# A 17-tap convolution in a graph layer: two of its three filter groups go from split operands to plain fp32 products

## The chip, the cores and the metric

The kernel runs on the 8 NeuronCores of one Trainium2 chip, four to a die, each core with its own 4 of the 32 batches and with no word between them. The metric is the device time of the slowest core in microseconds (us), start to end of one execution. Engines are named as the profile names them: PE is TensorE's matmul, PEld its weight load, DVE is VectorE, ACT is ScalarE, POOL is GpSimd, SP is SyncE.

## The reference, cut to what matters

One layer on x of shape (32, 256, 128) and an adjacency mask; `h` below is `relu(layernorm(x))`, and the result is `x + layer(h, adj)`.

```python
xc = transpose(h)                                   # channels first
c  = relu(bn1(conv1d(xc, conv1_w)))                 # 1 tap
c  = bn2(conv1d(c, conv2_w, pad=8))                 # 17 taps, 128 -> 128 channels
x_conv = transpose(relu(c + xc))
s  = h @ w_se.T + b_se                              # 3 values a node
A  = exp(-dist(s)) * adj
x_nmp = A @ relu(h @ w_msg.T + b_msg)
gi = concat(x_conv, x_nmp) @ w_ih.T + b_ih
gh = h @ w_hh.T + b_hh
r, z = sigmoid(gi_r + gh_r), sigmoid(gi_z + gh_z)
out = (1 - z) * tanh(gi_n + r * gh_n) + z * h
```

All inputs are fp32.

## The kernel before, in words

It is one straight program for each engine, with semaphores between them; each engine works through its own list in the order in which it is written, and there is no scheduler. A core holds 4 x 256 = 1024 tokens in two halves of 512, with 128 channels on the partitions.

**Front.** x arrives in four DMAs, VectorE and ScalarE normalise it, TensorE transposes it (L630), ScalarE writes `h`. TensorE then makes conv1 (L635) and the messages with the 3-value embedding (L641, L647).

**The 17-tap filter** is computed by a fast-filter scheme over four phases of the node index (slots of `c1`). Instead of 17 taps on all 1024 columns, it multiplies sums of tap weights (`w2_sum`) and single taps (`w2_raw`) with differences of the phases (`dif0`, `dif_ab`, `dif_cd`) and differences of these (`pair_ab`, `pair_cd`), each product 128 x 128 by 256 columns. There are three groups:

- group one: pairs (0,0), (0,1) and own (0), 5 + 4 + 5 = 14 products, already plain fp32 (`plain_group`, L620);
- group two: own (1), pairs (1,0), (1,1), 5 + 5 + 4 = 14 products;
- group three: own (2), pairs (2,0), (2,1), 4 + 4 + 4 = 12 products.

Groups two and three are made of split operands (`split_group`, L615). An operand is a high part in the type fp32r (rounded on writing) and a low part, the rest. A product is then three fp32r matmuls: high by high, high weight by low data, low weight by high data. ScalarE writes the high parts with `activation(Copy)` (`wa_hi`, `xa_hi`, `wb_hi`, `xb_hi`: eight instructions, L351 to L366), VectorE the low parts with a subtraction in the helper `low` (L426, eight instructions for these groups; it also makes `wg_lo` of the gate weights).

**TensorE's order around the change**: group one, `hidden_n` for both halves (the hidden part of the n gate, split operands), wait for `gn_act`, group two, `distances` (L664), group three, `aggregate` (L620, message by mask), the hidden parts of the r and z gates, then the gates proper from `agg_hi`, `agg_lo`, `xc` (named the gates below). Group two's own sum lies in PSUM bank 0, where `hidden_n(0)` was written, hence the wait for ScalarE's copy `ghn` (L372). ScalarE's order: embeddings `se`, high parts of group two, messages, high parts of group three, `p_own` (L368), `ghn` twice, two of four `factor` copies, the gate weights' high part, exponentials (L310), `agg_hi` (L385). VectorE's order: differences, low parts of group two, transpose of the features (L536), a low part of group three, two `factor` copies (L542), the other low parts of group three, `p_sum` (L553), `base` (L558), own and pair sums (L564, L571), mask products (L430), `wg_lo`, `xc_lo` (L582), own and pair sum of group three, `agg_lo` (L588). GpSimd makes the distance features from `se` in some 20 small operations (L249 to L267), then `half_h` and `res`.

Of the kernel before, what the change touches and what calls it, by code (L numbers as in the profile page):

```python
# [4 lines left out]
P = 128  # L5
# [13 lines left out]
QB = CORE_B * QN  # L19


TAPS = 17
STEP = CORE_B
PAD = 2 * STEP
UP, UC = QB + 6 * STEP, QB + 4 * STEP

N_SUMS = 20
S01, S23, S0123, S02, S13 = (slice(4 * k, 4 * k + 4) for k in range(5))
NW1, NW2 = 13, 12

MSGW = P + 4
FEAT = 32
# [17 lines left out]
def gnn_layer(nc, x_tok, x_chan, mask_t, first, bias_row, w2, wg, out):  # L50
    f32, f32r = mybir.dt.float32, mybir.dt.float32r
    ALU, ACT = mybir.AluOpType, mybir.ActivationFunctionType
    ctx = ExitStack()
    with ctx:
        def sb(name, shape, dt=f32):
            return ctx.enter_context(nc.sbuf_tensor(name, shape, dt))

        def sem(name):
            return ctx.enter_context(nc.semaphore(name))
# [4 lines left out]
        brow_hi, brow_low_row = sb("brow_hi", [2, MSGW], f32r), sb("brow_low_row", [2, MSGW])  # L64
        brow_parts, two_ones = sb("brow_parts", [2, MSGW], f32r), sb("two_ones", [2, P], f32r)
        w2_raw, w2_sum = sb("w2_raw", [P, TAPS, P]), sb("w2_sum", [P, N_SUMS, P])
        wa_hi, wa_lo = sb("wa_hi", [P, NW1, P], f32r), sb("wa_lo", [P, NW1, P], f32r)
        wb_hi, wb_lo = sb("wb_hi", [P, NW2, P], f32r), sb("wb_lo", [P, NW2, P], f32r)
        wg_raw = sb("wg_raw", [P, 3, 3 * P])
        wg_hi, wg_lo = sb("wg_hi", [P, 3, 3 * P], f32r), sb("wg_lo", [P, 3, 3 * P], f32r)  # L70
        ident, ones = sb("ident", [P, P]), sb("ones", [P, P])
# [11 lines left out]
        dif0 = sb("dif0", [P, 2, UC])  # L83
        dif_ab, pair_ab = sb("dif_ab", [P, 2, UP]), sb("pair_ab", [P, 2, UC])
        dif_cd, pair_cd = sb("dif_cd", [P, 2, UP]), sb("pair_cd", [P, 2, UC])
        xa_hi, xa_lo = sb("xa_hi", [P, 3, UC], f32r), sb("xa_lo", [P, 3, UC], f32r)
        xb_hi, xb_lo = sb("xb_hi", [P, 3, UC], f32r), sb("xb_lo", [P, 3, UC], f32r)
        p_own, p_sum = sb("p_own", [P, QB]), sb("p_sum", [P, 2 * QB])
        base, xc = sb("base", [P, TOK]), sb("xc", [P, TOK])
        xc_hi, xc_lo = sb("xc_hi", [P, HALF], f32r), sb("xc_lo", [P, HALF], f32r)  # L90
# [32 lines left out]
            sem(n) for n in ("tr_done", "h_done", "hh_done", "hl_done", "c1_mm", "c1_act"))  # L123
        s01_done, s23_done, s0123_done, s02_done, s13_done = (
            sem(n) for n in ("s01_done", "s23_done", "s0123_done", "s02_done", "s13_done"))
        wa_hi_done, wa_lo_done, wb_hi_done, wb_lo_done = (
            sem(n) for n in ("wa_hi_done", "wa_lo_done", "wb_hi_done", "wb_lo_done"))
        wg_hi_done, wg_lo_done = sem("wg_hi_done"), sem("wg_lo_done")
        d0_done, ab_done, pab_done, cd_done, pcd_done = (
            sem(n) for n in ("d0_done", "ab_done", "pab_done", "cd_done", "pcd_done"))  # L130
        xa_hi_done, xa_lo_done, xb_hi_done, xb_lo_done = (
            sem(n) for n in ("xa_hi_done", "xa_lo_done", "xb_hi_done", "xb_lo_done"))
        own_mm, pair_mm, own_act, ps_done, base_done, own_done, xc_done, xcr_done, xch_done, xcl_done = (
            sem(n) for n in ("own_mm", "pair_mm", "own_act", "ps_done", "base_done", "own_done", "xc_done", "xcr_done",
                             "xch_done", "xcl_done"))
# [26 lines left out]
        def flat(x):  # L162
            return x.rearrange("p d n -> p (d n)")
# [119 lines left out]
        def _(act):  # L283
            for g in (1, 3):
                at = slice(g * GROUP, (g + 1) * GROUP)
# [60 lines left out]
            for q in range(len(MSG_LOTS)):  # L346
                t0, nt, v = message_lot(q)
                act.wait_ge(ms_mm, q + 1)
                act.activation(se[:, t0:t0 + nt, :], v[:, :, P:P + 3], ACT.Copy).then_inc(se_act, 1)
            act.wait_ge(s02_done, 1)  # L350
            act.activation(wa_hi[:, 0:4], w2_sum[:, S02], ACT.Copy).then_inc(wa_hi_done, 1)  # L351
            act.wait_ge(ab_done, 1)
            act.activation(xa_hi[:, 0], dif_ab[:, 1, 0:UC], ACT.Copy).then_inc(xa_hi_done, 1)
            act.wait_ge(pab_done, 1)
            act.activation(flat(xa_hi[:, 1:3]), flat(pair_ab[:]), ACT.Copy).then_inc(xa_hi_done, 1)
            act.activation(wa_hi[:, 4:NW1], w2_raw[:, 0:TAPS:2], ACT.Copy).then_inc(wa_hi_done, 1)
            for q in range(len(MSG_LOTS)):
                t0, nt, v = message_lot(q)
                act.activation(msg[:, t0:t0 + nt, :], v[:, :, 0:P], ACT.Relu).then_inc(ms_act, 1)
            act.wait_ge(s13_done, 1)  # L360
            act.activation(wb_hi[:, 0:4], w2_sum[:, S13], ACT.Copy).then_inc(wb_hi_done, 1)
            act.wait_ge(cd_done, 2)
            act.activation(xb_hi[:, 0], dif_cd[:, 1, 0:UC], ACT.Copy).then_inc(xb_hi_done, 1)
            act.wait_ge(pcd_done, 1)
            act.activation(flat(xb_hi[:, 1:3]), flat(pair_cd[:]), ACT.Copy).then_inc(xb_hi_done, 1)
            act.activation(wb_hi[:, 4:NW2], w2_raw[:, 1:TAPS:2], ACT.Copy).then_inc(wb_hi_done, 1)  # L366
            act.wait_ge(own_mm, 1)
            act.activation(p_own[:], bank[B_OWN[0]][:, 0:QB], ACT.Identity, bias=bias_c[:, 1:2], scale=scale_c[:, 1:2])\  # L368
                .then_inc(own_act, 1)
# [29 lines left out]
        def _(dve):  # L399
# [25 lines left out]
            def low(lo, raw, hi):  # L425
                return dve.tensor_tensor(lo, raw, hi.bitcast(f32), ALU.subtract)  # L426
# [63 lines left out]
            for t in (4, 5, 6):  # L490
# [29 lines left out]
            dve.tensor_tensor(dif_cd[:, 0], c1[:, 3], c1[:, 0], ALU.subtract).then_inc(cd_done, 1)  # L520
            dve.tensor_tensor(dif_cd[:, 1, 0:UC], c1[:, 2, STEP:STEP + UC], c1[:, 1, 0:UC], ALU.subtract)\
                .then_inc(cd_done, 1)
            dve.wait_ge(wa_hi_done, 1)
            low(wa_lo[:, 0:4], w2_sum[:, S02], wa_hi[:, 0:4]).then_inc(wa_lo_done, 1)
            dve.wait_ge(cd_done, 2)
            dve.tensor_tensor(pair_cd[:], shifted(dif_cd[:, 0], UC), twice(dif_cd[:, 1, 0:UC]), ALU.subtract)\
                .then_inc(pcd_done, 1)
            dve.wait_ge(xa_hi_done, 1)
            low(xa_lo[:, 0], dif_ab[:, 1, 0:UC], xa_hi[:, 0]).then_inc(xa_lo_done, 1)
            dve.wait_ge(xa_hi_done, 2)  # L530
            low(flat(xa_lo[:, 1:3]), flat(pair_ab[:]), flat(xa_hi[:, 1:3])).then_inc(xa_lo_done, 1)
            dve.wait_ge(wa_hi_done, 2)
            low(wa_lo[:, 4:NW1], w2_raw[:, 0:TAPS:2], wa_hi[:, 4:NW1]).then_inc(wa_lo_done, 1)

            dve.wait_ge(feat_chain, 6)
            dve.transpose(feat_t[:].rearrange("p t s f -> p (t s f)"), feat[:].rearrange("p t s f -> p (t s f)"))\  # L536
                .then_inc(ft_done, 1)
            dve.wait_ge(wb_hi_done, 1)
            low(wb_lo[:, 0:4], w2_sum[:, S13], wb_hi[:, 0:4]).then_inc(wb_lo_done, 1)
            dve.wait_ge(ft_done, 1)  # L540
            for q in (0, 1):
                last = dve.tensor_copy(factor_rows(q), feat_t[32 * q:32 * q + 16])  # L542
            last.then_inc(fc_done, 1)
            dve.wait_ge(xb_hi_done, 1)
            low(xb_lo[:, 0], dif_cd[:, 1, 0:UC], xb_hi[:, 0]).then_inc(xb_lo_done, 1)
            dve.wait_ge(xb_hi_done, 2)
            low(flat(xb_lo[:, 1:3]), flat(pair_cd[:]), flat(xb_hi[:, 1:3])).then_inc(xb_lo_done, 1)
            dve.wait_ge(wb_hi_done, 2)
            low(wb_lo[:, 4:NW2], w2_raw[:, 1:TAPS:2], wb_hi[:, 4:NW2]).then_inc(wb_lo_done, 1)

            dve.wait_ge(pair_mm, 1)
            dve.wait_ge(own_act, 1)
# [55 lines left out]
        def _(pe):  # L608
            def products(terms):
                return [(w, x) for (wh, wl), (xh, xl) in terms for w, x in ((wh, xh), (wh, xl), (wl, xh))]  # L610

            def split_group(out_, terms, first=True, last_=True):
                pairs = products(terms)
                for q, (w, x) in enumerate(pairs):
                    last = pe.matmul(out_, w, x, start=first and q == 0, stop=last_ and q == len(pairs) - 1)  # L615
                return last

            def plain_group(out_, terms, first=True, last_=True):
                for q, (w, x) in enumerate(terms):
                    last = pe.matmul(out_, w, x, start=first and q == 0, stop=last_ and q == len(terms) - 1)  # L620
                return last
# [33 lines left out]
            def own_out(c):  # L655
                return bank[B_OWN[c]][:, 0:QB]

            def pair_out(c, d):
                return bank[B_PAIR[c]][:, d * QB:(d + 1) * QB]
# [65 lines left out]
                pe.wait_ge(hl_done, k + 1)  # L725
                hidden_n(k)

            def filter_part(out_, w, x, places):
                return split_group(out_, [((w[0][:, at], w[1][:, at]), (x[0][:, d,  t * STEP:t * STEP + QB], x[1][:, d,  t * STEP:t * STEP + QB]))
                                          for at, d, t in places])  # L730

            wa, xa, wb, xb = (wa_hi, wa_lo), (xa_hi, xa_lo), (wb_hi, wb_lo), (xb_hi, xb_lo)
            pe.wait_ge(gn_act, 1)
            pe.wait_ge(wa_lo_done, 2)
            pe.wait_ge(xa_lo_done, 1)
            filter_part(own_out(1), wa, xa, [(t if t < 4 else 12, 0, t) for t in range(5)]).then_inc(own_mm, 1)
            pe.wait_ge(xa_lo_done, 2)
            filter_part(pair_out(1, 0), wa, xa, [(4 + 2 * t, 1, t) for t in range(5)])
            filter_part(pair_out(1, 1), wa, xa, [(5 + 2 * t, 2, t) for t in range(4)]).then_inc(pair_mm, 1)

            pe.wait_ge(fc_done, 2)
            pe.wait_ge(ms_act, 3)
# [2 lines left out]
                distances(b)  # L745

            pe.wait_ge(own_act, 1)
            pe.wait_ge(wb_lo_done, 2)
            pe.wait_ge(xb_lo_done, 2)
            filter_part(own_out(2), wb, xb, [(t, 0, t) for t in range(4)]).then_inc(own_mm, 1)  # L750
            pe.wait_ge(ps_done, 1)
            filter_part(pair_out(2, 0), wb, xb, [(4 + 2 * t, 1, t) for t in range(4)])
            filter_part(pair_out(2, 1), wb, xb, [(5 + 2 * t, 2, t) for t in range(4)]).then_inc(pair_mm, 1)

            pe.wait_ge(own_done, 1)
            for b in range(CORE_B):
# [80 lines left out]
```

## Time and profile before

| | us |
|---|---|
| median of 3 runs (lowest, highest) | 60.63 (60.21, 62.24) |
| profiled execution: span of the slowest core | 58.6 |
| profiled execution: spans of the 8 cores | 57.1 to 58.6 |
| busy on the slowest core: PE, DVE, ACT, POOL | 48.7, 41.1, 27.6, 23.5 |

The span goes from the first to the last instruction of a core, so it is shorter than the time, which also holds what lies around it; the page lists no separate time for the profiled execution. Busy times are sums over stages that have different limits. A plain fp32 matmul appears in the trace as two instructions, an fp32r one as one.

### The profile page before, as it was taken

How to read it: one execution, taken by the hardware profiler on the slowest of the kernel's cores; microseconds unless marked ns; L12 is line 12 of the kernel's file. 1: busy time of each engine (PE TensorE's matmuls, PEld its weight loads, DVE VectorE, ACT ScalarE, POOL GpSimd, SP SyncE). 2: the span in 40 equal slices, each digit the busy share in tenths (PEclk: the TensorE clock that was granted, in tenths of full speed). 3: DMA queues.
4: the chain of work that ended last, by engine and by line, in shares of the span. 5: the costliest groups of instructions: out<-in, count | busy, mean ns of one | idle time of the engine just before them, and what ended most of it. 6: DMA issues, size and time to landing. Idle time of an engine off the chain costs nothing.

```text
span 58.6 us, 785 instructions; the slowest of 8 cores (57.1 to 58.6 us)
## 1 busy us (share of the span) xinstructions
PE 48.7 (83%) x261; PEld 41.9 (71%) x261; DVE 41.1 (70%) x90; ACT 27.6 (47%) x51; POOL 23.5 (40%) x42
## 2 busy tenths in 40 slices
PE   1999736999999999959999899999939999995000
PEld 1999534526999888829999699988828789992000
DVE  2006978147999999529999999999970404797930
ACT  0440466759215599999702912235800545453300
POOL 4400579499924989989930000000000049300000
PEclk9999997569999999999999999999999999999995
DMA  0688798403996000000000000000000000004022
GB/s 0 188 217 193 230 274 272 205 38 101 363 344 271 0 0 0 0 11 0 0 0 0 6 0 0 0 0 0 0 0 11 0 0 0 0 0 176 3 90 89
DMA packets 1736, 4.52 MB, mean 77 GB/s; under 512 B 194, under 2 KB 1092, under 8 KB 1476
## 3 DMA queue, kind: packets, MB, share of 16 engines
q1 hardware_dynamic: 1440, 4.20, 22.2%
q10 hardware_dynamic: 292, 0.26, 1.6%
q8 instruction: 2, 0.03, 0.3%
q14 instruction: 2, 0.02, 0.1%
HBM read 3.94 MB, written 0.52 MB: 76 GB/s over the span
## 4 chain that ended last, share of the span: by engine, by line
DVE 34%; PE 32%; POOL 14%; issue 8%; DMA 7%; ACT 0%; DVEq 0%; POOLq 0%
PE bank L615 12%; DMA xt<-x_tok 7%; PE bank L647 7%; DVE factor L542 5%; PE bank L635 5%; PE bank L620 4%; DVE mask L430 4%; DVE stats L403 3%; POOL feat L260 3%; DVE base L564 2%; DVE agg_lo L588 2%; DVE wb_lo L426 2%; PE bank L630 2%; POOL rstd L223 2%; DVE xb_lo L426 2%
## 5 line engine op out<-in xcount | busy, mean ns | idle before, releaser
L278 POOL TENSOR_TENSOR half_h<-tz,half_h 128x512 f32<-128x512 f32 x1 | 1.3, 1280 | 17.9 <-ACT tz L319 17.9
L698 PE MATMUL bank<-ones 128*128 128x128 f32 x28 | 5.6, 392 | 1.3 <-DVE two_ones L474 1.3
L698 PEld LDWEIGHTS bank<-ones 128*128 128x128 f32 x28 | 5.5, 303 | 1.3 <-DVE two_ones L474 1.3
L234 POOL TENSOR_TENSOR w_sum<-w_raw 128x512 f32<-128x512 f32 x3 | 4.7, 1586 | 0.7 <-DMA w_raw<-w 0.7
L615 PE MATMUL bank<-xa_hi,wa_hi 128*128 128x256 f32 x14 | 4.0, 287 | 0.6 <-ACT ghn L372 0.6
L615 PE MATMUL bank<-agg_hi,wg_hi 128*128 128x256 f32 (+1 forms) x9 | 3.5, 389 | 1.0 <-DVE agg_lo L588 1.0
L403 DVE BATCH_NORM_STATS2 stats<-xt 128x6 f32<-128x128 f32 x8 | 1.7, 280 | 3.6 <-DMA xt<-x_tok 3.6
L436 DVE SCALAR_TENSOR_TENSOR tr<-tr,ghn 128x256 f32<-128x256 f32 (+1 forms) x3 | 1.6, 520 | 3.7 <-ACT tr L314 3.7
L647 PE MATMUL bank<-first_sb,h 128*128 128x132 f32 x16 | 4.0, 404 | 0.0
L223 POOL TENSOR_TENSOR rstd<-var_eps,minus_half 128x4 f32<-128x4 f32 x2 | 2.1, 1070 | 4.6 <-DVE var_eps L413 4.6
L647 PEld LDWEIGHTS bank<-first_sb,h 128*128 128x128 f32 x16 | 3.8, 328 | 0.2 <-issue 0.2
L615 PE MATMUL bank<-xa_lo,wa_hi 128*128 128x256 f32 x14 | 3.9, 282 | 0.0
L615 PE MATMUL bank<-xa_hi,wa_lo 128*128 128x256 f32 x14 | 3.9, 280 | 0.0
L620 PE MATMUL bank<-dif,w_sum 128*128 128x256 f32 x16 | 3.8, 379 | 0.0
L615 PE MATMUL bank<-xb_hi,wb_hi 128*128 128x256 f32 x12 | 3.4, 286 | 0.3 <-issue 0.3
L314 ACT ACTIVATE tr<-bank,bias_c 128x256 f32<-128x256 f32 (+1 forms) x3 | 1.6, 541 | 4.4 <-PE bank L615 3.1
L620 PE MATMUL bank<-mask,msg 128*128 128x256 f32 x16 | 3.6, 379 | 0.0
L620 PE MATMUL bank<-xc,wg_raw 128*128 128x256 f32 x12 | 3.6, 378 | 0.0
L385 ACT ACTIVATE agg_hi<-bank 128x512 fp32r<-128x512 f32 x2 | 2.2, 1114 | 2.7 <-PE bank L620 2.7
L615 PE MATMUL bank<-h_hi,wg_hi 128*128 128x512 f32 (+1 forms) x8 | 3.5, 431 | 0.0
L310 ACT ACTIVATE bank<-bank 128x512 f32<-128x512 f32 x4 | 2.1, 588 | 3.0 <-PE bank L664 3.0
L630 PE MATMUL bank<-ident,xt 128*128 128x128 f32 x8 | 1.9, 374 | 1.8 <-DVE xt L417 1.8
(146 smaller groups left out, 151.1 us busy)
## 6 DMA issues: line engine op xcount, KB each, us to landing
w_raw<-w SPq DMA_DIRECT2D x1, 1088.0 KB, 9.6
mask<-mask_t SPq DMA_DIRECT2D x1, 1024.0 KB, 6.6
wg_raw<-wg SPq DMA_DIRECT2D x1, 576.0 KB, 10.5
res<-x_chan SPq DMA_DIRECT2D x1, 512.0 KB, 7.6
xt<-x_tok ACTq DMA_DIRECT2D x2, 128.0 KB, 4.3
xt<-x_tok SPq DMA_DIRECT2D x2, 128.0 KB, 4.1
out<-final SPq DMA_DIRECT2D x1, 256.0 KB, 2.3
out<-final SPq DMA_DIRECT2D x2, 128.0 KB, 1.8
```

Source lines behind the costliest of these rows:

```text
L223: pool.tensor_tensor(rstd[:, at], var_eps[:, at], minus_half1[:, at], ALU.pow).then_inc(rstd_done, 1)
L234: pool.tensor_tensor(w2_sum[:, k], w2_raw[:, a:a + 13:4], w2_raw[:, b:b + 13:4], ALU.add).then_inc(done, 1)
L403: last = dve.bn_stats(stats[:, t], xt[:, t])
L426: return dve.tensor_tensor(lo, raw, hi.bitcast(f32), ALU.subtract)
L430: dve.tensor_tensor(mask[:, b], bank[B_DIST[b]][:], mask[:, b], ALU.mult).then_inc(aff_done, 1)
L542: last = dve.tensor_copy(factor_rows(q), feat_t[32 * q:32 * q + 16])
L615: last = pe.matmul(out_, w, x, start=first and q == 0, stop=last_ and q == len(pairs) - 1)
L620: last = pe.matmul(out_, w, x, start=first and q == 0, stop=last_ and q == len(terms) - 1)
L630: last = pe.transpose(bank[B_TRANS[k]][:, q * P:(q + 1) * P], xt[:, t], ident[:])
L635: pe.matmul(bank[B_CONV1[k]][:], w1_sb, h[:, halves(k)], start=True, stop=True).then_inc(c1_mm, 1)
L647: last = pe.matmul(o[:, t], h_batch[:, j, :, b], wm_sb, start=False, stop=t == nt - 1)
L698: pe.matmul(bank[B_WARM][:, 0:P], ones[:], ones[:], start=True, stop=True)
```

## The change

Filter groups two and three use the differences and weights as they are, in plain fp32. The split copies, the operations that make them, their tiles and their semaphores go. `filter_part` now calls `plain_group`; TensorE waits for the sums and differences themselves.

```diff
-NW1, NW2 = 13, 12
-        wa_hi, wa_lo = sb("wa_hi", [P, NW1, P], f32r), sb("wa_lo", [P, NW1, P], f32r)
-        wb_hi, wb_lo = sb("wb_hi", [P, NW2, P], f32r), sb("wb_lo", [P, NW2, P], f32r)
-        xa_hi, xa_lo = sb("xa_hi", [P, 3, UC], f32r), sb("xa_lo", [P, 3, UC], f32r)
-        xb_hi, xb_lo = sb("xb_hi", [P, 3, UC], f32r), sb("xb_lo", [P, 3, UC], f32r)
...
         # ScalarE
-            act.wait_ge(s02_done, 1)
-            act.activation(wa_hi[:, 0:4], w2_sum[:, S02], ACT.Copy).then_inc(wa_hi_done, 1)
-            act.wait_ge(ab_done, 1)
-            act.activation(xa_hi[:, 0], dif_ab[:, 1, 0:UC], ACT.Copy).then_inc(xa_hi_done, 1)
-            act.wait_ge(pab_done, 1)
-            act.activation(flat(xa_hi[:, 1:3]), flat(pair_ab[:]), ACT.Copy).then_inc(xa_hi_done, 1)
-            act.activation(wa_hi[:, 4:NW1], w2_raw[:, 0:TAPS:2], ACT.Copy).then_inc(wa_hi_done, 1)
             for q in range(len(MSG_LOTS)):
                 t0, nt, v = message_lot(q)
                 act.activation(msg[:, t0:t0 + nt, :], v[:, :, 0:P], ACT.Relu).then_inc(ms_act, 1)
-            (the same four copies into wb_hi and xb_hi, with their waits)
...
         # VectorE
-            dve.wait_ge(wa_hi_done, 1)
-            low(wa_lo[:, 0:4], w2_sum[:, S02], wa_hi[:, 0:4]).then_inc(wa_lo_done, 1)
             dve.wait_ge(cd_done, 2)
             dve.tensor_tensor(pair_cd[:], ...)
-            (seven more low(...) of wa_lo, xa_lo, wb_lo, xb_lo, with their waits)
...
         # TensorE
-            def filter_part(out_, w, x, places):
-                return split_group(out_, [((w[0][:, at], w[1][:, at]), (x[0][:, d,  t * STEP:t * STEP + QB], x[1][:, d,  t * STEP:t * STEP + QB]))
-                                          for at, d, t in places])
-
-            wa, xa, wb, xb = (wa_hi, wa_lo), (xa_hi, xa_lo), (wb_hi, wb_lo), (xb_hi, xb_lo)
+            def filter_part(out_, x, d, taps):
+                return plain_group(out_, [(w, x[:, d, t * STEP:t * STEP + QB]) for t, w in enumerate(taps)])
+
+            def sums(k, n):
+                return [w2_sum[:, k.start + t] for t in range(n)]
+
+            def raw(first_tap):
+                return [w2_raw[:, t] for t in range(first_tap, TAPS, 4)]
+
             pe.wait_ge(gn_act, 1)
-            pe.wait_ge(wa_lo_done, 2)
-            pe.wait_ge(xa_lo_done, 1)
-            filter_part(own_out(1), wa, xa, [(t if t < 4 else 12, 0, t) for t in range(5)]).then_inc(own_mm, 1)
-            pe.wait_ge(xa_lo_done, 2)
-            filter_part(pair_out(1, 0), wa, xa, [(4 + 2 * t, 1, t) for t in range(5)])
-            filter_part(pair_out(1, 1), wa, xa, [(5 + 2 * t, 2, t) for t in range(4)]).then_inc(pair_mm, 1)
+            pe.wait_ge(s02_done, 1)
+            pe.wait_ge(ab_done, 1)
+            filter_part(own_out(1), dif_ab, 1, sums(S02, 4) + [w2_raw[:, 16]]).then_inc(own_mm, 1)
+            pe.wait_ge(pab_done, 1)
+            filter_part(pair_out(1, 0), pair_ab, 0, raw(0))
+            filter_part(pair_out(1, 1), pair_ab, 1, raw(2)).then_inc(pair_mm, 1)
...
             pe.wait_ge(own_act, 1)
-            pe.wait_ge(wb_lo_done, 2)
-            pe.wait_ge(xb_lo_done, 2)
-            filter_part(own_out(2), wb, xb, [(t, 0, t) for t in range(4)]).then_inc(own_mm, 1)
+            pe.wait_ge(s13_done, 1)
+            pe.wait_ge(cd_done, 2)
+            filter_part(own_out(2), dif_cd, 1, sums(S13, 4)).then_inc(own_mm, 1)
             pe.wait_ge(ps_done, 1)
-            filter_part(pair_out(2, 0), wb, xb, [(4 + 2 * t, 1, t) for t in range(4)])
-            filter_part(pair_out(2, 1), wb, xb, [(5 + 2 * t, 2, t) for t in range(4)]).then_inc(pair_mm, 1)
+            pe.wait_ge(pcd_done, 1)
+            filter_part(pair_out(2, 0), pair_cd, 0, raw(1))
+            filter_part(pair_out(2, 1), pair_cd, 1, raw(3)).then_inc(pair_mm, 1)
```

## Rows read from the trace of the kernel before

Times are in us from the start of the core's span.

**Rows 1.** Spans and mean granted TensorE clock of three of the cores.

```profile
core 1: 58.6 us, clock 0.959
...
core 6: 58.5 us, clock 0.916
core 7: 57.1 us, clock 0.978
```

**Rows 2.** Chain that ended last, core 6: start us, us, what.

```profile
26.21 0.70 ACT ghn L372
...
26.95 5.23 PE bank L615 x42
32.18 1.13 PE bank L664 x8
33.31 4.47 PE bank L615 x36
37.78 3.47 PE bank L620 x16
...
41.27 1.09 ACT agg_hi L385
...
42.38 1.10 DVE agg_lo L588
...
43.62 4.75 PE bank L615 x21
```

**Rows 3.** Chain that ended last, core 1.

```profile
31.60 1.13 DVE wb_lo L426
...
42.60 1.06 DVE agg_lo L588
```

**Rows 4.** PE timeline of core 1: start us, us, line, out<-in, count.

```profile
20.13 1.89 PE L620 MATMUL bank<-dif,w_sum 128*128 128x256 f32 x8
21.86 1.89 PE L620 MATMUL bank<-c,w_sum 128*128 128x256 f32 x8
...
23.83 0.59 PE L615 MATMUL bank<-h_hi,wg_hi 128*128 128x512 f32 x1
...
26.18 0.39 PE L615 MATMUL bank<-xa_hi,wa_hi 128*128 128x256 f32 x1 [0.60 <-ACT ghn L372]
26.41 0.28 PE L615 MATMUL bank<-xa_lo,wa_hi 128*128 128x256 f32 x1
...
31.13 0.28 PE L615 MATMUL bank<-xa_hi,wa_lo 128*128 128x256 f32 x1
...
43.80 0.47 PE L615 MATMUL bank<-agg_hi,wg_hi 128*128 128x512 f32 x1 [0.96 <-DVE agg_lo L588]
```

**Rows 5.** PE timeline of core 6, first of the hidden matmuls.

```profile
25.12 0.58 PE L615 MATMUL bank<-h_hi,wg_hi 128*128 128x512 f32 x1
```

**Rows 6.** Core 6 by stretch: PE, PEld, DVE, ACT, POOL busy us, then PEclk.

```profile
14.00:18.00 4.00, 2.94 (x11) 2.58 (x11) 4.00 (x4) 0.87 (x3) 3.85 (x7) 0.56 0.91 329
18.00:23.80 5.80, 5.80 (x21) 4.77 (x19) 5.80 (x11) 4.22 (x9) 5.63 (x11) 0.71 0.12 46
24.00:44.00 20.00, 19.62 (x129) 17.67 (x128) 17.73 (x23) 10.43 (x16) 4.41 (x5) 1.00 0.00 1
```

**Rows 7.** DVE line L426 alone, core 6: the low parts between 14 and 34.

```profile
14.00:34.00 20.00, 6.68 (x9) 0.83 0.22 80
```

**Rows 8.** ScalarE groups of core 6 by form: the longest high part.

```profile
L356 ACT ACTIVATE wa_hi<-w_raw 128x1152 fp32r<-128x1152 f32 x1 | 1.1, 1149 | 0.0
```

**Rows 9.** GpSimd timeline of core 6, two feature operations of one size.

```profile
23.01 1.31 POOL L265 TENSOR_SCALAR feat<-nsq_hi 128x8 f32<-128x8 f32 x1
24.41 0.21 POOL L266 TENSOR_TENSOR feat<-sq_a,minus_one 128x8 f32<-128x8 f32 x1
```

**Rows 10.** VectorE timeline of core 6.

```profile
22.91 1.34 DVE L426 TENSOR_TENSOR wa_lo<-w_raw,wa_hi 128x1152 fp32r<-128x1152 f32 x1
...
35.02 2.48 DVE L430 TENSOR_TENSOR mask<-bank,mask 128x512 f32<-128x512 f32 x4
```

More of the change, by code:

```diff
@@ L125, in gnn_layer @@
             sem(n) for n in ("s01_done", "s23_done", "s0123_done", "s02_done", "s13_done"))
-        wa_hi_done, wa_lo_done, wb_hi_done, wb_lo_done = (
-            sem(n) for n in ("wa_hi_done", "wa_lo_done", "wb_hi_done", "wb_lo_done"))
         wg_hi_done, wg_lo_done = sem("wg_hi_done"), sem("wg_lo_done")
@@ L130, in gnn_layer @@
             sem(n) for n in ("d0_done", "ab_done", "pab_done", "cd_done", "pcd_done"))
-        xa_hi_done, xa_lo_done, xb_hi_done, xb_lo_done = (
-            sem(n) for n in ("xa_hi_done", "xa_lo_done", "xb_hi_done", "xb_lo_done"))
         own_mm, pair_mm, own_act, ps_done, base_done, own_done, xc_done, xcr_done, xch_done, xcl_done = (
@@ L359, in _ @@
                 act.activation(msg[:, t0:t0 + nt, :], v[:, :, 0:P], ACT.Relu).then_inc(ms_act, 1)
[L360 to L366, printed above, removed]
             act.wait_ge(own_mm, 1)
@@ L527, in _ @@
                 .then_inc(pcd_done, 1)
[L528 to L533, printed above, removed]
             dve.wait_ge(feat_chain, 6)
@@ L537, in _ @@
                 .then_inc(ft_done, 1)
-            dve.wait_ge(wb_hi_done, 1)
-            low(wb_lo[:, 0:4], w2_sum[:, S13], wb_hi[:, 0:4]).then_inc(wb_lo_done, 1)
             dve.wait_ge(ft_done, 1)
@@ L543, in _ @@
             last.then_inc(fc_done, 1)
[L544 to L549, printed above, removed]
             dve.wait_ge(pair_mm, 1)
```

## The prediction

> **What bounds the kernel now.** Read the spans by core first, since the kernel is as slow as its slowest core: core 1 takes 58.6 us and core 6 takes 58.5, core 7 only 57.1 [rows 1]. Two cores therefore share the end, and they get there in different ways, so both chains have to be read.
>
> On core 6 the chain that ended last is TensorE's from the hidden gate on: 42 matmuls of filter group two from 26.95, the distances from 32.18, 36 matmuls of group three from 33.31, the aggregation from 37.78, and only then ScalarE's high part (1.09), VectorE's low part (1.10) and the gates from 43.62 [rows 2]. Between 24 and 44 its TensorE is busy 19.62 of 20 us, at a granted clock of 1.00 [rows 6]. On core 1 the same stretch of the chain goes through VectorE: the low part of group three's raw weights, 1.13 us from 31.60, stands in it, and so does the last low part of the aggregate from 42.60 [rows 3], for which TensorE stands idle 0.96 us before the gates at 43.80 [rows 4]. The reader is to see that VectorE's queue sets the gates' start on one kind of core and TensorE's own queue on the other.
>
> What makes the kinds differ lies earlier. Core 6 ran at a granted 0.56 of its clock between 14 and 18 us and 0.71 up to 23.8 (a part of each stretch at the 1.2 GHz level, the rest at 2.4) [rows 6], and so reaches the hidden gate's matmuls at 25.12 [rows 5], core 1 at 23.83 [rows 4]. The head start is spent waiting: group two starts at 26.18 on core 1 after a wait for ScalarE [rows 4], at 26.95 on core 6 [rows 2].
>
> The page of the profile gives a span for this execution and no separate time. The span of 58.6 is 2.0 under the median of the runs shown, 60.63; I take that as what lies around it and add it at the end.
>
> **The change, part by part.** *The products.* A term of 256 columns was three one-pass matmuls on split operands and becomes one plain fp32 matmul, which the trace records as two. Price of the split term: from the second matmul of group two, 26.41, to its last, 31.13, are 40 steps, 4.72/40 = 0.118 each, 0.354 a term [rows 4]. Price of the plain term: group one is plain already; its four terms from 20.13 to 21.86 take 1.73, 0.4325 each [rows 4]. They have the same width, the same kind of weights and full clock, so this is the very operation that the change puts in. Group two has 5+5+4 = 14 terms, group three 4+4+4 = 12. So 26 x (0.4325 - 0.354) = 2.04 us more on TensorE. Against this, the old groups also hold about 0.3 us of edges: group two took 5.23 where 42 steps are 4.96, and group three 4.47 to the aggregation where 36 are 4.25 [rows 2]; in each, the first step is longer than the rest (0.23 from 26.18 to 26.41 against 0.118, [rows 4]). No row shows a plain group behind such a wait. From above: the edges stay in full, 2.04; from below: the whole 0.49 of them vanishes, 1.55. I take 1.8, because a plain step, 0.216, is about as long as that first one, so that the two surpluses of 0.11 should go: 2.04 - 0.22.
>
> The Trainium skill (FP8 and Floating Point Precision, TensorE Precision Notes) has true fp32 as four passes through the array; TensorE: Matmul & The Clock Gate (Back-to-back issue gap) gives a step of 256/2.4 + 2.5, about 109 ns, at full clock. By these, an estimate, a plain term costs 0.437 and a split one 0.328, and the 26 terms cost 2.8 us more. The trace agrees on the plain term and shows 0.118 instead of 0.109 for a step of the split one; the measurement decides.
>
> *The low parts on VectorE.* Line L426 has nine instructions between 14 and 34 us on core 6, 6.68 us [rows 7]; one, the hidden gate's weights, stays (about 0.55 by its share of columns), so about 6.1 us go. On core 6 none of them is in the chain [rows 2], so this gives nothing. On core 1 they give what VectorE was late by.
>
> *The high parts on ScalarE.* Eight copies go, the longest 1.15 us [rows 8]. They stood ahead of the own-sum copy and the hidden gate's copy, for which group two waits (its bank is the gate's). On core 6 that copy starts at 26.21 [rows 2], right behind its last matmul, so ScalarE was free; group two still starts at 26.95. On core 1 it comes as early as core 6 allows: 26.95 - 25.12 = 1.83 us behind the first hidden matmul, 23.83 + 1.83 = 25.66 in place of 26.18: 0.5 us gained.
>
> *Waits.* TensorE no longer waits for the low parts but for the sums and differences themselves, which come earlier. No queue gets a wait it hadn't. What is late next is named in the sum.
>
> *GpSimd and the distances.* GpSimd's small feature operation took 1.31 us from 23.01 and the next of its size 0.21 [rows 9]; VectorE's 1152-column low part ran from 22.91 for 1.34 [rows 10]. The first was held for the length of the second. With the low parts gone the features are ready one to two us earlier. The distances wait for these, but also stand behind group two in TensorE's queue, which ends later than before; worth nothing here. The Trainium skill (SBUF — State Buffer, two separate sides) puts this down to an exclusive lock on a port pair that a two-input VectorE operation and a GpSimd operation share; the trace agrees, 1.31 beside 1.34.
>
> *The sum, core 6.* Group two from 26.95, distances 1.13, group three, aggregation: everything from there moves by 1.8, so the aggregation starts at 39.6. The aggregation also needs VectorE's four mask products (2.48 us from 35.02, [rows 10]). They follow the pair sum of group two, which is ready once that group has ended, about 33.2; pair sum and products are over by 37, ahead of 39.6. The aggregate's high and low part follow the last aggregation matmul as before, then the gates at 43.62 + 1.8 = 45.4; behind them nothing is touched. Span 58.5 + 1.8 = 60.3.
>
> *The sum, core 1.* 25.66, then core 6's distance from group two to the gates (43.62 - 26.95 = 16.67) plus 1.8: gates at 44.1 in place of 43.80, span 58.9. Its VectorE wait pays for most of the dearer products.
>
> The slowest core goes from 58.6 to 60.3: +1.7, and 60.63 + 1.7 = 62.3 us. With 1.55 and 2.04 for the products it is 62.1 and 62.6.
>
> **The rivals.** *Not slower: the end is set by cores of core 1's kind.* They lose only 0.3, so 60.9 us. For it: VectorE has 6.1 us less work, and core 1 is the slowest now. Against: core 6 is 0.1 us behind it with no such wait. It decides by when a core reaches the hidden gate's matmuls: span = that + 35.2 (60.3 - 25.12), so a loss of 2% (59.8) needs a core later than 24.6; core 6 was at 25.12. If no core's clock is low late enough, this holds.
>
> *Faster: VectorE's chain is the bound everywhere and the products cost no more than before.* Then core 1's gates start at 25.66 + 16.67 = 42.3, 1.5 earlier. Even so core 6 stays at 58.5, and the kernel at 60.5. To be faster by 2% the plain term must fall below 0.354 - 1.1/26 = 0.31, against 0.4325 in the rows.
>
> *The clock falls under denser work.* The rows show 1.00 through 20 us nearly without a gap [rows 6]. Should that stretch run at the 0.71 of 18 to 23.8, its 20 us would take 28, and the time is 70. The Trainium skill (TensorE: Matmul & The Clock Gate, Part 1) tells of a limiter to 13/16 of the clock when three cores of a die run dense matmuls; by it the 20 us would take 24.6, an estimate, and the trace shows no sign of it here.
>
> *The change does nothing on TensorE.* Plain operands could be lowered otherwise than in group one; the helper is the same, so I give this no chance of its own.
>
> **How the numbers follow.** A change under 2% (1.2 us) can't be told from none here. Forecast 0.74: 62.3, its own range 61.9 to 62.8. Core 1's kind sets the end 0.18: 60.9 (60.5 to 61.5). Faster mechanism 0.05, mostly at 60.5, with a little below. Clock 0.03. The range takes in the not slower case: 60.8 to 62.9. Over 2% slower is 61.84 and more: most of the forecast and the clock case, 0.72; within 2% the core 1 case and what the products could be cheaper by, 0.25; faster 0.03.
>
> **What would show it.** After: groups two and three at 0.43 a term, some 6.1 and 5.2 us long; group two starting 1.8 behind the first hidden matmul on every core; no idle time of TensorE from there to the aggregation's end; gates 0.5 us later than 43.80 or so on early cores and at 45.4 on late ones; ScalarE and VectorE some 5 to 6 us less busy. The prediction is wrong if a plain term is cheaper next to a split one, if the late cores don't recur, or if the mask products on VectorE hold the aggregation.

## The result, and the profile after

The changed kernel takes 62.34 us (median of 6 runs, 61.59 to 63.28), the kernel before 60.68 beside it (6 runs). The ratio is 1.028, 95% interval 1.021 to 1.036: slower by 2.1 to 3.6%. Runs in which one die was disturbed are left out of this and of the ratios below, which is why a ratio can differ a little from that of two medians.

Spans and granted clock of three cores of the profiled execution (61.85 us); the slowest is core 3:

```profile
core 1: 57.8 us, clock 0.990
...
core 3: 59.7 us, clock 0.959
core 4: 58.6 us, clock 0.948
```

Read it against [rows 1]. The spread has grown: before, the slowest core was 1.5 us over the fastest, here core 3 with 59.7 stands 1.9 over core 1 and 2.3 over the fastest (core 0, 57.4).

The chain that ended last on core 3 (start us, us, what), to be laid beside [rows 2]:

```profile
16.72 7.97 PE bank L581 x28
...
25.43 0.70 ACT ghn L349
...
26.17 6.31 PE bank L581 x28
32.48 1.14 PE bank L625 x8
33.63 8.85 PE bank L581 x40
...
42.50 1.09 ACT agg_hi L362
...
43.61 1.10 DVE agg_lo L549
...
44.85 4.75 PE bank L576 x21
```

Group two (L581 from 26.17) takes 6.31 where it took 5.23. Group three and the aggregation are one piece now, because both are plain: 8.85 from 33.63, where they took 4.47 + 3.47 = 7.94. That is +1.08 and +0.91, 1.99 us together. The distances (1.14), the aggregate's high and low part (1.09, 1.10) and the copy of the hidden gate (0.70) are what they were. From group two to the gates it is 44.85 - 26.17 = 18.68 us, before 43.62 - 26.95 = 16.67: +2.01.

The TensorE timeline of core 3 (start us, us, line, out<-in, count), beside [rows 4, 5]:

```profile
22.36 1.89 PE L581 MATMUL bank<-c,w_sum 128*128 128x256 f32 x8
...
24.34 0.59 PE L576 MATMUL bank<-h_hi,wg_hi 128*128 128x512 f32 x1
...
26.17 1.99 PE L581 MATMUL bank<-dif_ab,w_sum 128*128 128x256 f32 x8
...
28.43 4.05 PE L581 MATMUL bank<-pair_ab,w_raw 128*128 128x256 f32 x18
...
35.39 3.62 PE L581 MATMUL bank<-pair_cd,w_raw 128*128 128x256 f32 x16
38.84 3.62 PE L581 MATMUL bank<-mask,msg 128*128 128x256 f32 x16
```

The eight plain terms of group three's pairs, from 35.39 to 38.84, take 0.431 each; group one's, from 22.36 on, have the same record (1.89 for eight instructions) as before. There is no idle mark on any of these rows.

TensorE on core 1, whose clock never fell ahead of the hidden gate:

```profile
22.45 0.58 PE L576 MATMUL bank<-h_hi,wg_hi 128*128 128x512 f32 x1
...
24.28 1.99 PE L581 MATMUL bank<-dif_ab,w_sum 128*128 128x256 f32 x8
...
42.95 0.47 PE L576 MATMUL bank<-agg_hi,wg_hi 128*128 128x512 f32 x1 [0.29 <-DVE agg_lo L549]
```

It reaches the hidden gate 1.9 us ahead of core 3 and is 1.9 us ahead at the gates as well: both need 20.5 us in between (42.95 - 22.45, 44.85 - 24.34), and the other six are within 0.03 of that. Before, core 6 needed 18.5 and core 1 needed 20.0 [rows 2, 4, 5].

What became of the cover, on core 3: by stretch (PE, PEld, DVE, ACT, POOL busy us, then the granted clock), and VectorE's low parts alone between 14 and 34 us (the helper's line is now L403):

```profile
18.00:23.80 5.80, 5.80 (x22) 4.90 (x21) 4.36 (x9) 0.00 (x0) 5.55 (x14) 0.77 0.09 35
24.00:44.00 20.00, 19.91 (x95) 16.79 (x94) 12.59 (x16) 9.21 (x14) 1.92 (x1) 1.00 0.00 0
```

```profile
14.00:34.00 20.00, 0.55 (x1) 0.91 0.21 76
```

VectorE is busy 12.59 of the 20 us behind the hidden gate, against 17.73 [rows 6], and one low part is left of nine [rows 7]. TensorE is busy 19.91. GpSimd's last small feature operations, one of which took 1.31 us beside a low part of 1.34 [rows 9, 10], take 0.21 each now that VectorE works on nothing long beside them; the wider ones ahead of them still take 0.2 to 0.8 beside VectorE's differences:

```profile
21.58 0.21 POOL L255 TENSOR_SCALAR feat<-nsq_hi 128x8 f32<-128x8 f32 x1
21.74 0.21 POOL L256 TENSOR_SCALAR feat<-nsq_hi 128x8 f32<-128x8 f32 x1
22.04 0.21 POOL L257 TENSOR_TENSOR feat<-sq_a,minus_one 128x8 f32<-128x8 f32 x1
```

### The profile page after: what moved, and what is told of

Its sections match the earlier page's. It is cut to its first block, busy times and chain, and to the rows that moved or that the text cites. A ratio compares the mean times of both kernels' runs of the same rounds, so it can differ in the third digit from the quotient of the medians.

```text
span 59.7 us, 718 instructions; the slowest of 8 cores (57.4 to 59.7 us)
## 1 busy us (share of the span) xinstructions
PE 51.5 (86%) x235; PEld 43.3 (73%) x235; DVE 35.9 (60%) x82; ACT 22.7 (38%) x43; POOL 22.1 (37%) x42
## 4 chain that ended last, share of the span: by engine, by line
PE 71%; DMA 10%; DVE 6%; issue 4%; ACT 3%; SPq 1%; DVEq 0%
PE bank L581 43%; PE bank L576 13%; DMA first_sb<-first 10%; PE bank L608 7%; PE bank L596 3%; PE bank L625 2%; DVE agg_lo L549 2%; ACT agg_hi L362 2%; PE bank L591 2%; SPq L179 1%; DVE cand L436 1%; ACT ghn L349 1%; PE bank L602 1%; DVE final L445 1%; DVE res L430 1%
## 5 line engine op out<-in xcount | busy, mean ns | idle before, releaser
L659 PE MATMUL bank<-ones 128*128 128x128 f32 x28 | 6.1, 417 | 1.3 <-DVE two_ones L451 1.3
L581 PE MATMUL bank<-dif,w_sum 128*128 128x256 f32 x16 | 5.2, 479 | 1.2 <-issue 1.2
L581 PEld LDWEIGHTS bank<-dif,w_sum 128*128 128x128 f32 x16 | 3.8, 245 | 2.1 <-issue 1.4
L581 PE MATMUL bank<-pair_ab,w_raw 128*128 128x256 f32 x18 | 4.0, 379 | 0.0
L532 DVE SCALAR_TENSOR_TENSOR xc<-bank,scale_c,base 128x512 f32<-128x512 f32 x2 | 1.5, 752 | 3.9 <-PE bank L581 3.9
L549 DVE TENSOR_TENSOR agg_lo<-bank,agg_hi 128x512 fp32r<-128x512 f32 x2 | 2.2, 1088 | 2.7 <-ACT agg_hi L362 2.7
L581 PEld LDWEIGHTS bank<-pair_ab,w_raw 128*128 128x128 f32 x18 | 3.4, 190 | 0.5
L581 PE MATMUL bank<-pair_cd,w_raw 128*128 128x256 f32 x16 | 3.6, 379 | 0.0
L581 PE MATMUL bank<-mask,msg 128*128 128x256 f32 x16 | 3.6, 379 | 0.0
L345 ACT ACTIVATE p_own<-bank,bias_c,scale_c 128x256 f32<-128x256 f32 x1 | 0.6, 565 | 7.9 <-PE bank L581 7.9
L581 PE MATMUL bank<-xc,wg_raw 128*128 128x256 f32 x12 | 3.6, 378 | 0.0
L581 PEld LDWEIGHTS bank<-pair_cd,w_raw 128*128 128x128 f32 x16 | 3.0, 190 | 0.4
```

Source lines behind the costliest of these rows:

```text
L532: dve.scalar_tensor_tensor(xc[:, halves(k)], bank[B_PAIR[c]][:], scale_c[:, 1:2], base[:, halves(k)], ALU.mult, ALU.add).then_inc(xc_done, 1)
L549: dve.tensor_tensor(by_batch(agg_lo[:], k), in_bank(bank[B_AGG[k]][:]), by_batch(agg_hi[:], k).bitcast(f32), ALU.subtract).then_inc(agl_do ...
L659: pe.matmul(bank[B_WARM][:, 0:P], ones[:], ones[:], start=True, stop=True)
```

## The experiments

I measure each kernel by its time and by one length in its trace: from the first matmul of the hidden gate to the gates. Below, a late core is one whose TensorE comes to the hidden gate late, and an early core one whose TensorE doesn't. Before, the length is 18.5 us on cores 2, 4 and 6, the late ones, and 19.3 to 20.0 on the others; on cores 3, 5 and 7 (19.8) the whole difference is the wait for ScalarE's copy ahead of group two, 1.3 us longer than on core 6.

**Half the change: group three plain, group two split.**

```diff
-            filter_part(own_out(2), wb, xb, ...); the two pairs with wb, xb
+            plain_part(own_out(2), dif_cd, 1, sums(S13, 4)); the two pairs with pair_cd, raw(1), raw(3)
-            (the copies and low parts wb_hi, xb_hi, wb_lo, xb_lo)
```

> Only filter group three is plain, group two stays split. I count on each core from the first hidden-gate matmul to the gates (before: 18.5 us on the late core 6, 19.9 on cores 1 and 7; after the change: 20.5 on every core). Theory (TensorE's queue is the bound, a plain term costs 0.0785 us more): 12 terms cost 0.94, so a late core needs 19.45; an early core, whose group two still waits for ScalarE, 20 to 20.7. Time over the kernel before about 1.3% longer (61.5). Rival (VectorE's chain is the bound and the 3.3 us of low parts of group three that go are worth something): early cores fall below 19.9 and the time is that of before or less.

61.54 us (4 runs) against 60.58 for the kernel before (13 runs), no verdict. TensorE on core 1:

```profile
24.32 0.59 PE L600 MATMUL bank<-h_hi,wg_hi 128*128 128x512 f32 x1
...
26.15 0.39 PE L600 MATMUL bank<-xa_hi,wa_hi 128*128 128x256 f32 x1
...
43.73 0.47 PE L600 MATMUL bank<-agg_hi,wg_hi 128*128 128x512 f32 x1 [0.29 <-DVE agg_lo L573]
```

19.41 us, and 19.4 on all eight cores: 18.5 + 12 x 0.0785 for the late ones, as expected. The early ones I had wrong (20 to 20.7). Group two starts 1.82 to 1.84 us behind the first hidden matmul on every core: with group three's four copies gone from its queue, ScalarE comes to the hidden gate's copy in time. The rival's "early cores fall below 19.9" came true, by ScalarE's queue and not by VectorE's, and the time did not fall with it, because the slowest core is another one.

**The other half: group two plain, group three split.**

> Only filter group two is plain, group three stays split. Theory: 14 terms cost 1.10, so a late core needs 19.6 from the first hidden-gate matmul to the gates; an early core gains back the wait of group two for ScalarE only as far as the high parts of group three leave the queue, so 19.6 to 20.3. Time about 1.6% over before (61.6). Together with the kernel with group three plain the two losses should add up to the whole change's 2.0 us. Rival: if not the products but something that both groups share costs the time, each half costs nearly the whole 2 us, or nothing.

61.43 us against 60.58, ratio 1.019 [1.009, 1.030]: slower, and whether by 2% is open. Core 4, late, and core 0, early:

```profile
24.78 0.58 PE L600 MATMUL bank<-h_hi,wg_hi 128*128 128x512 f32 x1
...
26.60 1.99 PE L605 MATMUL bank<-dif_ab,w_sum 128*128 128x256 f32 x8
...
44.29 0.47 PE L600 MATMUL bank<-agg_hi,wg_hi 128*128 128x512 f32 x1 [0.29 <-DVE agg_lo L573]
```

```profile
22.76 0.58 PE L600 MATMUL bank<-h_hi,wg_hi 128*128 128x512 f32 x1
...
24.57 1.99 PE L605 MATMUL bank<-dif_ab,w_sum 128*128 128x256 f32 x8
```

Early cores start group two 1.8 us behind the first hidden matmul here too, though group three's four copies still stand in ScalarE's queue. So it takes the copies of both groups to hold the hidden gate's copy; without either four it is in time. The length is 19.51 us on core 4, and 19.5 to 19.6 on all cores; 18.5 + 14 x 0.0785 is 19.6. The halves cost 0.9 and 1.0 on a late core, the whole costs 2.0: they add up within 0.1 us, and the cost goes by the number of terms.

**Both groups plain, the sixteen operations that make the parts stay.** The products are those of the change; ScalarE and VectorE still make the parts, which nobody reads.

```diff
 (kernel before)
-            filter_part(...) of groups two and three
+            plain_part(...) of groups two and three
```

> Both groups plain, but all sixteen operations that make the high and low parts stay, read by nobody. Theory: on a late core they stand in nobody's way, so 20.5 us from the first hidden-gate matmul to the gates, as in the changed kernel; an early core keeps its wait for ScalarE (up to 3.1 us in place of 1.83), so 21 to 21.8. Time as the changed kernel or up to 1% over it: 62.3 to 62.9. Rival (the removed operations were on the path of the slowest core): 64 or more.

62.76 us against 60.58, ratio 1.028 [1.016, 1.040]; the change itself has 1.028 [1.021, 1.036]. Core 0, late, needs 20.50 us. Core 1, early:

```profile
22.20 0.58 PE L615 MATMUL bank<-h_hi,wg_hi 128*128 128x512 f32 x1
...
25.32 1.99 PE L620 MATMUL bank<-dif_ab,w_sum 128*128 128x256 f32 x8 [1.38 <-ACT ghn L372]
...
44.02 0.47 PE L615 MATMUL bank<-agg_hi,wg_hi 128*128 128x512 f32 x1 [0.32 <-DVE agg_lo L588]
```

21.82 us: it waits 1.38 for ScalarE's copy. The seven early cores of this run lose 1.3 us more than the changed kernel's; the late one loses nothing more, and is still the slowest (59.9, the next 59.6). So the removed operations are worth 1.3 us on early cores and nothing on a late one, and in the time no more than the width of these intervals, about 1%.

**Split products without the low parts.** Groups two and three with three fp32r matmuls a term, but the high part is used in the low part's place and VectorE's eight subtractions are gone; this kernel leaves the low parts out of its result.

> Both groups split, three fp32r matmuls a term as before, but the high part stands in for the low part and the eight VectorE subtractions (6.1 us) are gone: the products leave the low parts out. Theory: VectorE is off the slowest core's path, so a late core stays at 18.5 us from the first hidden-gate matmul to the gates; core 1's kind goes from 19.9 to about 19; early cores that wait for ScalarE keep 19.8. Time 60.2 to 60.7, no difference that counts. Rival (VectorE's chain sets the end everywhere): 1.5 us or more faster, 59.2.

60.25 us against 60.58, ratio 0.995 [0.990, 1.000]. Core 4, late, and core 0, early:

```profile
24.99 0.58 PE L599 MATMUL bank<-h_hi,wg_hi 128*128 128x512 f32 x1
...
26.82 5.20 PE L599 MATMUL bank<-xa_hi,wa_hi 128*128 128x256 f32 x42
...
43.47 0.47 PE L599 MATMUL bank<-agg_hi,wg_hi 128*128 128x512 f32 x1 [0.29 <-DVE agg_lo L572]
```

```profile
22.58 0.58 PE L599 MATMUL bank<-h_hi,wg_hi 128*128 128x512 f32 x1
...
25.70 5.18 PE L599 MATMUL bank<-xa_hi,wa_hi 128*128 128x256 f32 x42 [1.38 <-ACT ghn L372]
...
42.33 0.47 PE L599 MATMUL bank<-agg_hi,wg_hi 128*128 128x512 f32 x1 [0.30 <-DVE agg_lo L572]
```

18.48 and 19.75 us, as before the change: the early cores wait for ScalarE, with or without the low parts. 6.1 us less work on VectorE bring half a per cent, 1% at most. That ends the rival by which VectorE's chain sets the end everywhere. Whether core 1's kind falls to 19 us isn't shown: no core of this trace comes to the hidden gate between 22.9 and 24.99, where core 1 came before.

**Fill the idle stretch ahead of group one.** What makes a late core? In the changed kernel's core 3 the granted clock was at its 1.2 GHz level for a part of 18 to 23.8 (0.77), after 1.2 us in which TensorE stood idle ahead of group one.

```diff
+            for _ in range(4):
+                pe.matmul(bank[B_WARM][:, 0:P], ones[:], ones[:], start=True, stop=True)
             pe.wait_ge(s01_done, 1)
             pe.wait_ge(d0_done, 1)
```

> The changed kernel with four more products of ones by ones on TensorE between the messages and the wait for the first filter difference, where it stands idle 0.8 to 1.2 us. Theory: late cores are late because the granted clock falls after this idle stretch (core 3 of the changed kernel: full until about 17.4 us, half until 20.8); filled, group one runs at full clock, every core comes to the hidden gate before 23.3 us, and the path behind stays 20.5 us. Time 60.0 to 61.0 instead of 62.3. Rival (the fall has another cause): late cores as before, 62.3 or a little more.

62.30 us (4 runs), as the changed kernel; the kernel before takes 60.78 beside it (7 runs). The late core of the profiled run is core 2; its TensorE timeline, and its stretches (granted clock behind the five busy times):

```profile
12.76 4.11 PE L608 MATMUL bank<-first_sb,h 128*128 128x132 f32 x16
16.67 1.91 PE L673 MATMUL bank<-ones 128*128 128x128 f32 x8
18.37 2.23 PE L581 MATMUL bank<-dif,w_sum 128*128 128x256 f32 x8
```

```profile
14.00:16.00 2.00, 2.00 (x10) 2.00 (x10) 1.89 (x3) 0.25 (x2) 0.70 (x1) 0.91 1.06 410
16.00:18.00 2.00, 2.00 (x11) 2.00 (x11) 2.00 (x5) 1.20 (x5) 0.75 (x4) 0.50 0.13 49
18.00:20.00 2.00, 2.00 (x9) 1.78 (x9) 2.00 (x5) 0.12 (x1) 1.84 (x4) 0.74 0.03 8
20.00:22.00 2.00, 2.00 (x11) 1.76 (x10) 1.10 (x3) 0.00 (x0) 1.92 (x7) 1.00 0.00 0
```

As the one cause of late cores, the idle stretch is refuted. The clock goes down before 16 us, in the middle of the messages, while TensorE is busy 2.00 of 2.00 us, ahead of the stretch that I filled; TensorE's last idle times lie before 9.39 us (1.60 and 0.45). The changed kernel's own trace holds such a core too, core 4, which has no idle stretch ahead of group one:

```profile
14.00:16.00 2.00, 2.00 (x10) 2.00 (x10) 2.00 (x3) 0.36 (x2) 1.31 (x1) 0.75 0.96 387
```

Idle time doesn't tell a falling core from another in either place: core 1 of the changed kernel stood idle 0.84 us ahead of group one, and its core 7 1.52 us ahead of the transpositions, and both kept 1.00. Core 3's fall, right behind the idle stretch, is of another kind; whether filling the stretch makes that kind rarer isn't shown: no core of this one trace has it, and 4 of 32 cores were over 1 us above the median of all, against 12 of 48 for the changed kernel. What brings the clock down stays open.

**Hold one of GpSimd's tap sums.** VectorE's first difference took 1.78 us in the changed kernel, beside GpSimd's sum of taps 1 and 3 (core 0):

```profile
14.23 1.78 DVE L487 TENSOR_TENSOR dif<-c 128x544 f32<-128x544 f32 x1
```

```diff
+            pool.wait_ge(d0_done, 1)
             tap_sum(S13, 1, 3, s13_done)
```

> The changed kernel, where GpSimd makes the sum of taps 1 and 3 only after VectorE's first difference (dif0), which had stood 1.1 us behind it (1.78 us for an operation that takes 0.7 elsewhere). Theory: the first difference is ready 0.8 us or more earlier, group one starts that much earlier on every core, and the idle stretch in front of it shrinks, so fewer cores come late; the path from the first hidden-gate matmul to the gates stays 20.5 us. Time 60.5 to 61.5. Rival (the features, now later by up to 1.3 us, hold the distances): the path grows to 21 or more and the time stays.

61.59 us against 60.78, ratio 1.014 [1.001, 1.028], a little above what I expected, and not told apart from the changed kernel's 1.028 by these intervals. The difference on core 0:

```profile
14.67 0.71 DVE L488 TENSOR_TENSOR dif<-c 128x544 f32<-128x544 f32 x1
```

0.71 us. Cores whose clock didn't fall come to the hidden gate 0.8 us earlier (median 21.64, before that 22.48). The path behind stays 20.5 on all cores, so the later features hold nothing. The rest of a late start is clock: one core of eight, core 7, was low twice ahead of the hidden gate (0.53 from 10 to 12 us, 0.50 from 18 to 20) and ended 2.9 us behind the next.

**Keep the split products, take the order.** ScalarE copies the own sum and the hidden gate ahead of the messages and most of group three's high parts; VectorE makes `wb_lo` of the tap sums ahead of the transposition; GpSimd's long sum into `res` waits for the pair sums.

```diff
             (ScalarE) high parts of group two, wb_hi[:, 0:4]
+            p_own, ghn
             messages
             high parts xb_hi and wb_hi[:, 4:] of group three
-            p_own, ghn
...
             (GpSimd)
             pool.wait_ge(s_res, 16)
+            pool.wait_ge(xc_done, 2)
             pool.tensor_tensor(res[:], res[:], half_h[:], ALU.add).then_inc(rh_done, 1)
```

> The kernel before with its split products, reordered: ScalarE copies the own sum and the hidden gate ahead of the messages and of group three's high parts, the low part of the sums of taps 1 and 3 goes ahead of the features' transposition, and GpSimd's sum into res waits until the pair sums are done. Theory: what the change gave early cores (group two 1.83 us after the first hidden matmul instead of 3.1) needs only the order, not plain products; every core then needs 18.5 us from the first hidden-gate matmul to the gates, early ones 1.3 less than before. Late cores stay, so the time is 59.6 to 60.6. Rival: group three's parts come too late in the new order and the path stays near 19.8.

60.55 us against 60.78 (4 and 7 runs, no verdict), and 18.5 us on all eight cores of the profiled run. What the change had given early cores, group two 1.83 us behind the first hidden matmul, comes from the order alone, without dearer products.

**The same with the held tap sum.**

> The same reordered split kernel, with GpSimd's sum of taps 1 and 3 held until the first difference is made. Theory: group one starts about 0.8 us earlier on every core, fewer late cores, 18.5 to 19 us from there to the gates: 58.3 to 59.5, faster than both kernels. Rival: with the hidden gate reached earlier, ScalarE's and VectorE's parts for group three hold TensorE, the path grows to 19.5, and the time is 59.5 to 60.2.

59.19 us against 60.78 (4 and 7 runs, no verdict). Core 4, TensorE and ScalarE:

```profile
22.14 0.58 PE L617 MATMUL bank<-h_hi,wg_hi 128*128 128x512 f32 x1
...
23.96 0.39 PE L617 MATMUL bank<-xa_hi,wa_hi 128*128 128x256 f32 x1
...
40.67 0.47 PE L617 MATMUL bank<-agg_hi,wg_hi 128*128 128x512 f32 x1 [0.32 <-DVE agg_lo L590]
```

```profile
22.53 0.56 ACT L362 ACTIVATE p_own<-bank,bias_c,scale_c 128x256 f32<-128x256 f32 x1 [2.15 <-PE bank L622]
23.22 1.38 ACT L366 ACTIVATE ghn<-bank,bias_c 128x512 f32<-128x512 f32 x2
```

The copy `ghn` starts at 23.22, 1.08 us behind the first hidden matmul; the gates come after 18.53 us. The same kernel once more, in more runs:

> The reordered split kernel with the held sum of taps 1 and 3 once more, unchanged, in more rounds. On its first visit its slowest core had a median of 57.05 us over four runs where the kernel before has 58.45. Theory: each core comes to the hidden gate 0.5 us or more earlier and goes on to the gates in 18.5 us; time 58.5 to 59.5, 2 to 3% under before. Rival: that was luck with late cores, and it lands within 1.5% of before.

58.69 us against 60.02 (6 and 11 runs), ratio 0.962 [0.954, 0.969]. This beats both kernels, with all three fp32r products kept.

Four more warm-up products on TensorE ahead of the first transposition (`WARM_UP` 18 in place of 14):

> The same kernel with 18 instead of 14 warm-up products, some 0.8 us more work on TensorE before the first transposition. Theory: what makes the slowest core is a fall of the granted clock ahead of the hidden gate; one kind of it comes in conv1 and the message bias, after 1.5 us of idle time behind the warm-up, and gets rarer when that is filled: time 58.3 to 59.2, fewer cores over 1 us above the median. Rival: the falls come as often, as they did when the later idle stretch was filled, and the time is the same.

58.04 us against the same 60.02, ratio 0.963 [0.957, 0.969]. Cores over 1 us above the median: 2 of 48, against 5 of 48 without the four products, and none of its 48 cores had a mean granted clock under 0.96, against 3. The medians differ by 1.1%, the ratios not at all: it may help against late cores, and these runs don't settle it.

The 31 runs of the kernel before that were taken beside the experiments, and those of five others, by the mean granted clock of each core (us, medians of spans; for the last row the later six runs of ten):

| kernel | runs | slowest core | cores at 0.985 or more | cores under 0.96 |
|---|---|---|---|---|
| before | 31 | 58.3 | 57.3 | 58.05 |
| changed | 6 | 59.9 | 57.9 | 59.65 |
| copies stay | 4 | 60.55 | 59.1 | 60.05 |
| no low parts | 10 | 58.1 | 57.4 | 58.3 |
| split, order | 4 | 58.4 | 55.85 | 58.5 |
| split, order and held sum | 6 | 56.5 | 55.3 | 58.0 |

A core at 0.985 or more loses 0.6 by the change, one with a low clock 1.6. The time goes mostly by the second kind. How often it comes changes from one series of runs to the next with the same kernel (before: 16 of 56 cores under 0.96 in one series, 6 of 88 in a later one), so kernels are best compared within a series.

## Why the prediction was right, and where it was off

The forecast was 62.3 us, and the kernel takes 62.34, 2.8% over before. By its steps:

*What bounds the kernel.* Right for the kind that sets the time: only the late cores have TensorE's queue as their bound, and the changed kernel is as slow as they are. The early cores were not one kind, though. I took core 1, held by VectorE, for all of them. Core 1 had its own fall of the clock, from 9 to 13 us, and so came between the others; cores 3, 5 and 7 were held by ScalarE's copy (group two 3.1 us behind the first hidden matmul, not 1.83), and without low parts early cores still need 19.75. The kernel with no low parts and the one that keeps the copies show both sides: VectorE's work can go, and come back, and the time moves by no more than about 1%.

*The price of the products.* Right for the term, too low for the sum. I took 1.8 us, on the ground that the surplus of the first step in each group would go; measured are 1.99 in the pieces of the chain and 2.01 between group two and the gates, so the edges stayed (group two takes 6.24 us from its first start to the distances', 14 terms are 6.06; before, it took 5.16 where 42 steps are 4.96). The upper bound, 2.04, was the value. The halves, 0.9 and 1.0, add up to it within 0.1.

*High parts.* Right that group two would start 1.83 us behind the first hidden matmul on every core; it does on all eight. Which of them held ScalarE's copy was not asked; the two half kernels show that either group's four may stay, and that only all eight hold it. Core 1 gains the 0.5 us of the prediction by this, the cores held by ScalarE gain 1.3.

*Low parts, GpSimd, distances.* Right: low parts go from nine to one between 14 and 34, the long feature operation falls to 0.21, the distances start behind group two with no wait. The Trainium skill (SBUF — State Buffer, two separate sides) gives the loser of the shared pair nothing until the winner's instruction is over. The trace agrees for the first difference as well: 1.78 us with GpSimd's sum beside it and 0.71 without, and on core 0 it ends 0.6 us behind that sum.

*The sums by core.* Late: 20.3 us from the first hidden matmul to the gates were in it, 20.5 measured. Core 1's kind: 20.3 (44.1 - 23.83), 20.5 measured. In the profiled run the late core came at 24.34, not 25.12, which made its span 59.7 and not 60.3; over the six runs the slowest core has 59.1 to 60.8, median 59.9. So the 62.3 is in part luck. The products were 0.2 too low; the late core was taken to come later than it did, which made the span 0.4 too high in all; and what lies around the span was taken as 2.0, where it is 2.15 to 2.5 in these six runs (median 2.45) and 2.1 to 2.26 in the 31 runs of the kernel before. The misses cancel. Some 0.25 us of the loss thus lies outside the spans, and no run shows why.

*The rivals.* That early cores set the end would have given 60.9; six of the eight cores of the profiled run are early (57.4 to 58.1 us), but one late core is enough, and each of the six runs had a slowest core of 59.1 or more. It was closer than the chance of 0.18 suggests: the latest core of the profiled run came to the hidden gate at 24.34, short of the 24.6 that I had asked for a loss of 2%. The faster mechanism is refuted by the kernel without low parts, and by a plain term of 0.431 us. Under denser work the clock stays at 1.00 from 24 to 44 with TensorE busy 19.91 of 20 us. The limiter to 13/16 of the clock, which the Trainium skill tells of (TensorE: Matmul & The Clock Gate, Part 1), shows in no row of this stretch.

## What to carry to other kernels

When several cores share the end, read the chain of each kind of core: an operation that stands in the chain of the slowest one may be worth nothing, because the next core, 0.1 us behind here, doesn't have it. Price a swap of matmul forms by the step between starts of the same form in the same trace, times the terms, and don't write off the edges. Waits that early cores have and late ones don't are a cushion; taking them away widens the spread and moves the time only if the late cores gain too, and often the order of one queue gives the same as the dearer arithmetic.

## What the runs showed of the hardware that was not expected

The granted clock fell from 2.4 to 1.2 GHz while TensorE was busy without a gap (core 2 with the filled stretch: busy 2.00 of 2.00 us in each stretch from 14 on, clock 0.91, then 0.50 from 16 to 18; core 4 of the changed kernel in the same way). Between 24 and 44 us it stayed at 1.00 on every core of every trace taken here (12 traces). A core with a low clock ahead of the hidden gate ended up to 3.5 us behind the next (a run of the reordered split kernel: 59.5 us at a mean clock of 0.924, the next 56.0), more than the change cost.
